# Two-layer graph network on 8 cores: one load and one evacuation moved, first block's order changed

**Profile.** How to read it: one execution, slowest core, us unless ns; L and a number is a source line. 1 busy time by engine, 2 the same in 40 slices (tenths; PEclk the granted TensorE clock), 3 DMA queues, 4 the chain that set the end, 5 groups by cost and what they waited for, 6 DMA issues and landing times.

```text
span 665.9 us, 9521 instructions; the slowest of 8 cores (658.4 to 665.9 us)
## 1 busy us (share of the span) xinstructions
PE 640.3 (96%) x3530; PEld 329.7 (50%) x3530; DVE 469.3 (70%) x831; ACT 357.7 (54%) x769; POOL 97.1 (15%) x123
## 2 busy tenths in 40 slices
PE   5998999599999999999999999989999999999998
PEld 2343444244444444444445765645555555555554
DVE  6997697467874534665454778879999897788141
ACT  5885995455587540454331557457576664654010
POOL 2454252123354410000000000000000000000000
PEclk8999999799999999999999999999999999999999
DMA  8996678789979810665453294001110000000001
GB/s 256 314 310 210 173 182 262 198 268 270 316 243 300 234 67 1 158 161 122 112 86 105 76 246 112 1 0 48 53 59 17 1 1 0 1 1 1 0 1 52
DMA packets 69567, 83.57 MB, mean 125 GB/s; under 512 B 30480, under 2 KB 37648, under 8 KB 69520
## 3 DMA queue, kind: packets, MB, share of 16 engines
q1 hardware_dynamic: 69520, 82.95, 43.7%
HBM read 75.27 MB, written 0.85 MB: 114 GB/s over the span
## 4 chain that ended last, share of the span: by engine, by line
PE 69%; DVE 12%; DMA 8%; ACT 6%; issue 4%; SPq 1%; POOL 0%; DVEq 0%; ACTq 0%; POOLq 0%
PE z_ps L1676 30%; PE z_ps L1509 24%; PE o_ps L1570 8%; DMA m_reg<-adjT_in 5%; PE o_ps L1779 4%; DVE bst L710 2%; ACT junk L1271 2%; DMA s_reg<-x_in 1%; DMA s_reg<-adjT_in 1%; PE z_ps L1779 1%; DVE h_reg L715 1%; DVE bst L854 1%; DVE m_reg L989 1%; ACT s_reg L1311 1%; ACT x_reg L1317 1%
## 5 line engine op out<-in xcount | busy, mean ns | idle before, releaser
L1676 PE MATMUL z_ps<-h_reg,x_reg 128*128 128x416 f16 x1248 | 222.0, 339 | 2.7 <-DVE s_reg L1029 1.8
L1676 PEld LDWEIGHTS z_ps<-h_reg,x_reg 128*128 128x128 f16 x1248 | 121.4, 98 | 99.9 <-issue 3.4
L1509 PE MATMUL z_ps<-x_reg,h_reg 128*128 128x512 fp8e4 x592 | 132.9, 382 | 8.2 <-DVE m_reg L822 7.1
L1509 PE MATMUL z_ps<-m_reg,h_reg 128*128 128x512 fp8e4 (+1 forms) x576 | 105.9, 340 | 2.8 <-POOL h_reg L685 1.7
L1509 PEld LDWEIGHTS z_ps<-x_reg,h_reg 128*128 128x128 f16 x592 | 57.8, 99 | 78.4 <-issue 9.3
L1509 PEld LDWEIGHTS z_ps<-m_reg,h_reg 128*128 128x128 f16 x576 | 54.7, 97 | 45.5 <-issue 4.3
L1373 ACT ACTIVATE h_reg<-m_reg 128x832 f16<-128x832 f32 x52 | 46.6, 896 | 48.7 <-PE z_ps L1676 37.0
L1364 ACT ACTIVATE m_reg<-o_ps,dot_junk 128x416 f32<-128x416 f32 x104 | 66.4, 690 | 11.6 <-DVE m_reg L1013 5.0
L1570 PE MATMUL o_ps<-m_reg 128*128 128x512 f16 x312 | 71.2, 379 | 0.7 <-DVE m_reg L822 0.7
L1509 PE MATMUL z_ps<-own_reg,h_reg 128*128 128x512 fp8e4 x288 | 65.3, 384 | 5.9 <-POOL h_reg L685 5.9
L995 DVE TENSOR_TENSOR h_reg<-m_reg,h_reg 128x832 f16<-128x832 f32 x52 | 52.9, 1018 | 13.0 <-ACT h_reg L1373 12.5
(11 more groups left out here) (199 smaller groups left out, 708.3 us busy)
## 6 DMA issues: line engine op xcount, KB each, us to landing
m_reg<-adjT_in SPq DMA_DIRECT2D x48, 512.0 KB, 9.7
s_reg<-adjT_in SPq DMA_DIRECT2D x30, 512.0 KB, 9.8
s_reg<-W_in SPq DMA_DIRECT2D x36, 256.0 KB, 8.8
s_reg<-x_in SPq DMA_DIRECT2D x26, 256.0 KB, 4.2
x_reg<-x_in SPq DMA_DIRECT2D x12, 512.0 KB, 14.0
h_reg<-adjT_in SPq DMA_DIRECT2D x10, 416.0 KB, 4.9
x_reg<-a_in SPq DMA_DIRECT2D x4, 512.0 KB, 6.6
m_reg<-adjT_in SPq DMA_DIRECT2D x7, 256.0 KB, 5.0
```

The source lines that it names most:

```text
L1509: mm = nc.tensor.matmul(z_ps[:, k, 0:width(n)], h0[:, 2 * p + u, s, k * P:(k + 1) * P], a_buf(g)[:, u, 0:width(n)], start=p == 0 and u == ...
L1676: mm = nc.tensor.matmul(z_ps[:, k, 0:OWN], h1[:, 2 * p + u, hs, k * P:(k + 1) * P], hl_ring[:, q % HL_RING, ps, u], start=q in starts and ...
```

**Starting point.**

| what | value |
|---|---|
| time, median of 3 (lowest to highest) | 667.59 us (667.12 to 667.85) |
| the profiled execution: its own time | 667.66 us |
| its span on the slowest core, core 2 | 665.9 us |
| spans of cores 0, 1, 3, 4, 5, 6, 7 | 658.4, 661.3, 662.7, 659.7, 663.4, 663.3, 659.9 us |
| mean granted TensorE clock of core 0, core 2 | 0.997, 0.992 |
| busy on core 2: TensorE, VectorE, ScalarE, GpSimd | 96%, 70%, 54%, 15% |
| TensorE's waits on core 2: VectorE (m_reg L822), GpSimd (h_reg L685) | 8.1 us in 2, 7.5 us in 4 |
| DMA, core 2, in 100 to 110 and in 110 to 120 us | 306 and 147 GB/s |

**Reference program.**

```python
def reference(x, adj, W0, b0, W1, a1):            # x: 3327x512, adj: 3327x3327 of 0 and 1
    h = relu(layernorm(x))
    A = (adj != 0)
    x = x + A @ (h @ W0 + b0) / A.sum(axis=0)[:, None]
    h = relu(layernorm(x))
    ht = (h @ W1).reshape(N, 4, 512).transpose(1, 0, 2)
    e = leaky_relu(src[:, :, None] + dst[:, None, :], 0.01) + adj[None]   # src, dst: ht with a1
    att = softmax(e, axis=-1)
    return x + einsum('hij,hjd->hid', att, ht).mean(axis=0)
```

**Patch.** SyncE's load of the third vector of a1 moves from step 24 to step 26 (`A_STEPS`; `W1_STEPS[3]` is 22). VectorE's `block_low` of block 1 moves from the start of step 26 into step 25, ahead of that step's conversions (`EARLY_LOW` is 25). In block 0 the groups and the statistics' order change, the roots stand behind the activations of both tiles of a step, and TensorE takes the first three pairs tile by tile. W0's maximum, row and scale, which stood inside step 12, are spread over steps 12 to 14. There are 28 matmuls ahead of the first step, for 20.

```diff
@@ -56,15 +56,15 @@
 SPARE_TILE = 12
 A_BC_TILE = 16
 XL_RING = 6
-WAKE = 20
+WAKE = 28
 R_RING = 3
 MEAN_AT = 6
 T_RING = 3
 HL_RING = 3
 
 
-GROUPS0 = [(0, 2), (2, 4), (4, 6), (6, 8), (8, 12), (12, 16), (16, 20), (20, 24), (24, NT)]
-STATS0 = [0, 4, 6, 10, 12, 14, 16, 18, 20, 22, 24, 26]
+GROUPS0 = [(0, 2), (2, 4), (4, 6), (6, 8), (8, 10), (10, 14), (14, 18), (18, 22), (22, NT)]
+STATS0 = [0, 4, 6, 8, 10, 14, 16, 18, 20, 22, 24, 26]
 
 GROUPS1 = [(4, 8), (0, 4), (8, 12), (12, 16), (16, 20), (20, 24), (24, 26)]
 SUM1_STEP = [56, 60, 64, 68, 72, 80]
@@ -75,14 +75,16 @@
 COUNTS = 4
 COUNT_LAG = 4
 W0_MAX_STEP = 11
-W0_STEP = PAIRS - 1
+W0_STEP = PAIRS + 1
+BY_TILE = 3
 W1_CHUNKS = KT * H
 LATE_STEP = PAIRS - 3
 
 W1_STEPS = [*range(19, 24), *range(27, 37), 40]
-A_STEPS = [W1_STEPS[0] - 3, W1_STEPS[0] - 1, W1_STEPS[KT - 1] + 2, W1_STEPS[2 * KT - 1] + 1]
+A_STEPS = [W1_STEPS[0] - 3, W1_STEPS[0] - 1, W1_STEPS[KT - 1] + 4, W1_STEPS[2 * KT - 1] + 1]
 W1_END = W1_STEPS[-1] + 1
 OWN_MAX_STEP = 24
+EARLY_LOW = 2 * PAIRS - 1
 TURN_LAG = 2
 TURN_RING = 4
 RUN_PAIRS = 10
@@ -1040,10 +1042,10 @@
                     if t == GROUPS0[0][1] - 1:
                         ln_variances(dve, *GROUPS0[0], t + 1)
                         ln_scalars(dve, *GROUPS0[0], 0)
+                low0(0)
                 ln_variances(dve, *GROUPS0[1], STATS0[1])
-                low0(0)
+                convert(0)
                 ln_scalars(dve, *GROUPS0[1], 1)
-                convert(0)
                 for s in range(PAIRS):
                     if s + 2 < len(STATS0):
                         for t in range(STATS0[s + 1], STATS0[s + 2]):
@@ -1060,15 +1062,16 @@
                             ln_scalars(dve, *GROUPS0[c], c)
                     if s == W0_MAX_STEP:
                         w0_maximum()
-                    if s == W0_STEP:
-                        w0_row()
-                        w0_scale()
 
 
                 for s in range(PAIRS, STEPS):
                     n, p = divmod(s, PAIRS)
-                    if p == 0:
+                    if p == 0 and s != EARLY_LOW + 1:
                         block_low(n - 1)
+                    if s == W0_STEP - 1:
+                        w0_row()
+                    if s == W0_STEP:
+                        w0_scale()
                     if n < NB - 1 and 3 <= p < 3 + IT:
                         pre((n - 1) * IT + p - 3)
                     if s == E_STEP:
@@ -1093,6 +1096,9 @@
                         if s == at + 1:
                             ln_scalars(dve, *GROUPS1[c], NG0 + c)
                     chunk = [c for c in range(W1_CHUNKS) if s == W1_STEPS[c]]
+                    if s == EARLY_LOW:
+
+                        block_low(n)
                     for i, g in enumerate(convs(s)):
                         convert(g)
                         if g == (OWN_BLK + 1) * PAIRS - 1:
@@ -1101,7 +1107,7 @@
 
                             for c in chunk:
                                 w1_chunk(c)
-                    if s == PAIRS:
+                    if s == W0_STEP:
                         for k in range(KT):
                             w0_low(k)
                     if not convs(s):
@@ -1378,24 +1384,23 @@
                 relu0(0)
                 high0(0)
                 relu0(1)
+                high0(1)
                 ln_root(act, *GROUPS0[1], 1)
-                high0(1)
                 counted_to = 0
                 for s in range(PAIRS):
                     if s < PAIRS - 1:
                         relu0(2 * s + 2)
                         high0(2 * s + 2)
+                        relu0(2 * s + 3)
+                        high0(2 * s + 3)
                     for c in range(2, NG0):
                         if closes(c, s):
                             ln_root(act, *GROUPS0[c], c)
-                    if s < PAIRS - 1:
-                        relu0(2 * s + 3)
-                        high0(2 * s + 3)
                 for s in range(PAIRS, STEPS):
                     n, p = divmod(s, PAIRS)
                     if p == 0:
                         block_high(n - 1)
-                    if s == PAIRS:
+                    if s == W0_STEP:
                         for k in range(KT):
                             w0_high(k)
                     if s == E_STEP + 1:
@@ -1512,6 +1517,18 @@
                                                   stop=p == PAIRS - 1 and u == 1 and s == 1)
                     return mm
 
+                def first_pair(p):
+
+                    pe.wait_ge(a_ready, p + 1)
+                    for u in range(2):
+                        low0_done(pe, 2 * p + u)
+                        for k in range(KT):
+                            for s in range(2):
+                                mm = nc.tensor.matmul(z_ps[:, k, 0:BW], h0[:, 2 * p + u, s, k * P:(k + 1) * P],
+                                                      a_buf(p)[:, u, 0:BW], start=p == 0 and u == 0 and s == 0,
+                                                      stop=False)
+                    mm.then_inc(a_pe, 1)
+
                 def sum_pair(n, p):
 
                     pe.wait_ge(a_ready, n * PAIRS + p + 1)
@@ -1535,13 +1552,6 @@
                         mm = block_matmuls(n, PAIRS - 1, k)
                         if k < KT - 1:
                             mm.then_inc(g_bank, 1)
-                        if n == 0 and k == 1:
-                            pe.wait_ge(s_w0mx, 1)
-                            nc.tensor.transpose(o_ps[0:1, 2, 0:P], w0mx[:], ident[:]).then_inc(w0_turned, 1)
-                        if n == 0 and k == 2:
-                            pe.wait_ge(w0_one, 1)
-                            nc.tensor.matmul(o_ps[:, 2, P:P + 1], w0m[0:1, 0:1].broadcast_to((1, P)),
-                                             ident[0:1, 0:1], start=True, stop=True).then_inc(s_w0max, 1)
                     mm.then_inc(a_pe, 2)
 
                 def neighbours(n):
@@ -1622,10 +1632,19 @@
                 keep_awake(WAKE)
                 for s in range(STEPS):
                     n, p = divmod(s, PAIRS)
-                    if p < PAIRS - 2:
+                    if s < BY_TILE:
+                        first_pair(p)
+                    elif p < PAIRS - 2:
                         sum_pair(n, p)
                     elif p == PAIRS - 2:
                         sum_last(n)
+                    if s == W0_STEP - 2:
+                        pe.wait_ge(s_w0mx, 1)
+                        nc.tensor.transpose(o_ps[0:1, 2, 0:P], w0mx[:], ident[:]).then_inc(w0_turned, 1)
+                    if s == W0_STEP - 1:
+                        pe.wait_ge(w0_one, 1)
+                        nc.tensor.matmul(o_ps[:, 2, P:P + 1], w0m[0:1, 0:1].broadcast_to((1, P)),
+                                         ident[0:1, 0:1], start=True, stop=True).then_inc(s_w0max, 1)
                     for b in range(NB):
                         if s == count_step[b]:
                             neighbours(b)
```

**Forecast.** TensorE, 96% busy, was taken to bound the kernel. Without the stop at block 2 the time was 659.6 us; W0's scale gave -1.3 and block 0 +0.2, so 658.5 us, range 655.5 to 662.0.

**After the run.** The kernel now needs 0.77% more time.

| | before | after |
|---|---|---|
| time, median | 667.9 us (6 runs) | 672.67 us (671.42 to 674.76, 6 runs) |
| span of the slowest core | 665.9 us (core 2) | 670.9 us (core 7) |
| spans of the other cores | 658.4 to 663.4 us | 665.0 to 670.7 us |
| the last two pairs of block 0 start on TensorE, all cores | 55.42 to 56.82 us | 65.17 to 65.91 us |
| TensorE's wait at the start of block 2, by core | 1.75 to 7.14 us | none on six cores, 0.32 and 2.19 us on two |

The ratio is 1.0077, 95% interval 1.006 to 1.0095: slower by 0.8%, where 1.4% faster was forecast. Ratios compare all fast runs of two kernels, so they differ a little from the quotient of the medians; one run of the kernel before (766.14 us) and one of a later kernel (713.25 us) fell in a slower state of the chip and are left out of them. Both parts of the change acted: block 2 lost its stop, and block 0 grew by 10 us.

A forecast was written before the change was run, and what follows sets the result against it.

The forecast's parts named there:

- the term for block 0: Block 0: earlier start and no waits for variances against ScalarE standing still about 1 us per closing step; net +0.2 us.
- the earlier start of 1 to 2 us: Block 0: it was to start 1 to 2 us earlier, though its end hangs on the last tiles.
- The stop at block 2: Start of block 2: TensorE's wait for block_low and slow matmuls, 8.8 us on core 2, would go, leaving 659.6 us.
- TensorE's wait of 1.08 us at step 15: Step 15: spreading W0's scale takes this stop away, as the conversion no longer stands behind four w0_low.
- the 0.3 us: Inside step 12: spreading W0's scale should also take away some 0.3 us there.
- W0's part: Steps 12 and 15: spreading W0's scale removes a 1.08 us stop and some 0.3 us, counted as -1.3 us.
- The other side: Block 0 ends 2.5 us later and the stop returns at block 2's projections: about 670 us; slower given 0.03.

**Why the prediction was wrong.**

**The main cause of the outcome.** The changed kernel is 0.8% slower because block 0 ends 10 us later, and it does so because the roots moved behind both tiles of a step. With the roots alone put back, the changed kernel takes 665.74 us against 668.96 us of the kernel before on that chip (0.9941); with the roots alone moved, the kernel before takes 676.65 us (1.0112). The smaller first groups and the new order of the statistics are not the cause: they stood in the first of these two. Of the 9.5 us by which TensorE's last pairs of the block start later (65.6 for 56.1 us, medians of the eight cores), 8.0 go with the roots put back, and 1.5 stay and belong to the rest of the change.

**The step that failed** is the term for block 0. It named a mechanism (ScalarE stands still for VectorE's scalars in each closing step, the one in which a group's root is taken) but priced it at about 1 us a step, weighed against earlier starts, and put the net effect at +0.2 us, from -2 to +2.5. The stop measures 2.02 us in five of its eight places and 1.54 to 2.90 us in the others (the root's and the scalars' own time is 0.82 us), ScalarE's waits for VectorE in the block rise from 5.9 to 16.4 us, and the last pairs start at 65.91 us on the slowest core instead of 55.88. What the price left out is what the moved root makes coincide: when both tiles are done GpSimd starts the odd tile's low part in the same moment as VectorE its scalars, and VectorE's first two operations on four elements then last 0.88 and 0.65 us instead of 0.15 and 0.16. That is 0.73 + 0.49 = 1.2 us in five of the eight groups and 0.5 to 1.0 us in the other three, 8.3 us in all. One wait more in the changed kernel, which lets GpSimd start only behind the scalars, brought the stop to 0.82 us in most groups, the last pairs to 57.54 to 58.22 us and the time to 665.46 us (0.9941). So holding GpSimd back gives 7.7 of the 9.5 us, nearly all that putting the roots back gives, with the roots still behind both tiles; the last pairs then start 1.8 us later than before (medians of the cores), inside the range that the term had given. The price of 1 us a step fits scalars with nothing beside them.

The +0.2 us does not follow from the term's own figures either: seven closing steps at 1 us, less the 0.45 us in each that ScalarE no longer waits for variances, are 3.9 us, and 1.9 to 2.9 us with the earlier start of 1 to 2 us taken off.

The Trainium skill, "SBUF — State Buffer", section "Who interferes with whom", says that a VectorE instruction with two SBUF inputs contends with a GpSimd instruction that reads SBUF, and that one with at most one input outside the 2-port modes does not. The trace agrees: both held operations have two inputs in SBUF and end within 0.03 us of GpSimd's, and the statistics, with one input, take 1.27 us for two tiles with GpSimd's low part beside them (at 34.36 us in the kernel before) and 1.28 us without (at 42.40 us in the changed one).

**Left out as well:** the wait ahead of the last pairs is longer (3.86 to 3.89 us for 1.67 before), the granted clock falls to 0.50 (1.2 GHz) in it or just behind it, and their 32 matmuls take 8.46 to 10.02 us for the 7.07 us that they take with the roots back: 1.4 to 3 us more.

**The stop at block 2** was read rightly: it came from the vector load that held back the adjacency loads, and from block_low behind a conversion. It is gone on six cores of the changed kernel, with 0.32 and 2.19 us left on the others. But its worth was put too high. The kernel before with that part alone (the load moved, and block_low ahead of the conversions) has a ratio of 0.9925, some 5 us less, where 667.6 - 659.6 = 8 us had been taken. Its two cores that keep no stop span 656.5 and 656.6 us, as forecast. The others have one further on: at the start of block 5 four cores wait 2.58 to 3.21 us, with slow matmuls behind it (5.11 to 5.30 for 3.61 us), where before three cores had waited 0.16 to 1.48 us; the slowest core waits 1.22 us at block 2 and 3.09 us at block 3. In the changed kernel six cores wait 0.78 to 2.45 us at block 5. The forecast assumed that after block 2 nothing else could stop TensorE. Whether the loads that VectorE waits for there come later because the cores now run closer together was not tried, and stays open.

**Right:** TensorE's wait of 1.08 us at step 15 is gone in every kernel with W0's scale spread out, and stands in both that had it as before. The stretch from the last pairs of block 0 to step 14 takes 10.87 us for 11.11 (core 0, with the roots put back, and before): W0's two small matmuls now stand behind steps 12 and 13, and 0.24 us of the 0.3 us are gone. TensorE's first matmuls of the block come 0.6 to 2.0 us earlier. That start was worth nothing: with the roots put back the block's last pairs still start 1.5 us later than before. This takes back what W0's part gives, and the changed kernel without its moved roots (0.9941) is no faster than the kernel before with the part at block 2 alone (0.9925).

**The sum,** slowest core against slowest core: block 0's last pairs 10.0 us later, their slow matmuls 2.9 us, W0's part -1.3 us, the stop at block 2 -8.8 us, the stop that is left there 2.2 us. That is 5.0 us, and the spans differ by 5.0 us (670.9 and 665.9).

**The other side,** named as block 0 longer by 2.5 us and the stop back at the projections of block 2, about 670 us, had the right half in block 0, four times too small; no kernel showed a stop at those projections.

**What to carry to other kernels.**

Before moving an instruction in one engine's list, write down what each other engine starts in that moment: the moved root took ScalarE's filler work away, and set VectorE's and GpSimd's operations against each other; here the second was nearly the whole cost. A chain of tiny two-input VectorE operations beside GpSimd's work lasted 1.2 us longer in most groups, and holding GpSimd back by some 1.1 us was cheaper than letting it run. A stop that differs from core to core is worth less than its largest value when another core, or a later block, has one of nearly the same size.

**What the runs showed of the hardware that was not expected.**

A VectorE operation held by GpSimd shows in the profile as busy, not as waiting: 0.88 us for four elements a partition, where 0.15 us is the time without. The tell is that VectorE's busy time rises (469.3 to 475.5 us, and 468.4 us with GpSimd held back) with the same count of instructions, and that such an operation ends within 0.03 us of GpSimd's.
